# A selective-scan and convolution kernel: the scan's decays exponentiated and multiplied in place in PSUM, its states kept in SBUF

## Chip, cores and metric

The kernel runs on one core of one Trainium2 chip. The metric is device time in microseconds (us) of one execution, median of the runs shown. All data are fp32.

## What is computed

Two layers on an input of 4 images x 256 channels x 64 x 64. The first is a bidirectional selective scan over channel groups: each pixel's 256 channels are 8 tokens of 32 channels, projected to 64 inner channels with 16 states each. Cut to what matters:

```python
xz = xf @ W_in;  xp, z = xz[..., :DIN], xz[..., DIN:]
xs = concat([xp, xp[:, ::-1]])               # forward and backward
dts, Bs, Cs = split(xs @ W_x)
delta = softplus(dts @ W_dt + 2 * b_dt)
def step(h, (d, u, B, C)):                   # 8 tokens
    dA = exp(d[:, :, None] * A)
    h = dA * h + (d * u)[:, :, None] * B[:, None, :]
    return h, einsum('bdn,bn->bd', h, C)
y = y1 + y2[:, ::-1] + skips;  y = y * gelu(z);  y = y @ W_out
x = x + group_norm(y)
```

The second layer is two snake-convolution blocks (3x3 convolutions, tanh offsets, bilinear samples, group norms, SiLU) on the result. The change is in the first layer.

## The kernel before

Images are worked off one after the other (`one_image`). An image's scan has 16 tiles of 256 pixels; a tile has 4 slots v = 0 to 3, one for each pair of 128 pixels s and half h of the inner channels (`following`). A slot has 128 pixels on the partitions and, along the free dimension, 8 tokens x 16 states x 32 channels. Tokens come in 4 pairs p: one of the forward and one of the backward scan, 1024 elements together (`pair`). So the slot's recurrence is a chain over pairs 1, 2, 3 and back over 3, 2, 1, 0. `walk` runs the slots, tiles 2 to 13 as a hardware loop over two tiles. Each engine has its own program in written order; semaphores join them.

What each engine does in slot v:

- **TensorE** forms the exponents of slot v+1, d times A, in 4 rounds r of two 512-wide matmuls on 32 rows (L496, `ROUNDS` = pairs 1, 2, 3, 0) into the one buffer `p_dec`, and sums slot v-1's states over n into `p_y` with an identity (L506, 16 matmuls of 256 columns in four groups, `sums`), with two for the shares (L509) and two for the skip (L512). Between these stand the next tile's projections, transposes and outputs (`misc`).
- **ScalarE** exponentiates each round from `p_dec` to the SBUF buffer `dec` (L861), two slots deep, and copies with Identity: the first inputs of a slot into PSUM (`first_inputs`, L868), and three of the running states from PSUM to SBUF (`keep`, L877, L880, L883). Softplus, Gelu and evictions of the next tile come between.
- **VectorE** runs the chain in `states` (L1194 to L1232), 16 operations of 1024 elements, with the running state in the PSUM halves a and b of `p_du`: multiply by the decay, add the input, and where the scan comes back, add the backward state to the forward one that `keep` stored in `hs` (L1218, L1225, L1230). Besides: `shares` (L1130, L1132, L1134; twice a tile), `gate` (L1143), `deltas` (L1151 to L1162; once a tile, in slot 2 behind the ninth operation) and `tile_stats` (L1168).
- **GpSimd** waits until slot v-1's chain is complete, then multiplies that slot's states by C in place (`times_c`, L395, 4 operations of 1024) and forms the inputs delta u B of slot v+1 (`inputs`, L402, 4 operations of 1024) into `g`, two slots deep.

The chain's state halves and the order of rounds are all there is in the way of a plan:

```python
par = v % 2
a, b = p_du[:, 2 * par:2 * par + 2, :], p_du[:, 2 - 2 * par:4 - 2 * par, :]
d, gs, to = dec[:, par, :, :], g[:, par, :, :], hs[:, par, :, :]
```

Of the kernel before, what the change touches and what calls it, by code (L numbers as in the profile page):

```python
# [5 lines left out]
def two_layer_program(nc, w, out):  # L6
# [19 lines left out]
    ARENA = 38704  # L26
# [5 lines left out]
    with ctx:  # L32
# [16 lines left out]
        a_log = sb("a_log", [P, HALVES, N])  # L49
        mask = sb("mask", [P, D])  # L50
# [12 lines left out]
        same4 = sb("same4", [P, P])  # L63
# [89 lines left out]
        p_dec = ps("p_dec", [P, 2, 512])  # L153
        p_du = ps("p_du", [P, 4, 512])
# [13 lines left out]
        g_in = sem("g_in")  # L168
        chain = sem("chain")
        kept = sem("kept")  # L170
# [3 lines left out]
        cb_step = sem("cb_step")  # L174
        cb_ok = sem("cb_ok")
        soft_act = sem("soft_act")
        soft_vec = sem("soft_vec")
        delta_ok = sem("delta_ok")
        stat0 = sem("stat0")
# [48 lines left out]
        MID = FIRST | {"inner0": 8, "inner1": 9, "dts": 10, "dto0": 11, "back1": 12, "out": 13}  # L228
        LAST = {"back1": 8, "out": 9, "back0": 10}
        TAIL = {"back1": -2, "out": -1}  # L230
        OPS = 16
# [7 lines left out]
        ROUNDS = (1, 2, 3, 0)  # L239
# [43 lines left out]

        def order(t, c):

            return t[:, 0::2, :] if c == 0 else t[:, 7::-2, :]
# [33 lines left out]
        def grid(a):  # L320
# [5 lines left out]
                   (same64, "same64"), (gn0, "gn"), (c1_off, "off1"), (same4, "same4"), (v1, "v1"), (v2, "v2"), (off_b, "off_b"))  # L326
# [55 lines left out]
        def _(pool):  # L382
# [4 lines left out]
            def times_c(T, v):  # L387

                buf, s = (T.buf, (v - 1) // 2) if v else (1 - T.buf, 1)
                par = (v + 1) % 2  # L390
                for r in range(4):
                    ns = slice(4 * r, 4 * r + 4)
                    part = hs[:, par, :, :].rearrange("p t (n d) -> p t n d", d=D)[:, :, ns, :]
# [10 lines left out]

            def slot(T, v):

                pool.wait_ge(chain, T.at(4 * OPS, OPS * v + OPS))
                if not (T.first and v == 0):
                    times_c(T, v)
                if not (T.last and v == 3):  # L410
                    if v == 3:
                        pool.wait_ge(misc_free, T.use("dut1") + 2)
                    inputs(*following(T, v))

            def one_image(image):
                T = lead_of(image)
# [13 lines left out]
        def _(pe):  # L430
# [68 lines left out]
            def sums(T, v, r):  # L499
# [14 lines left out]
                if r == 3:  # L514
                    i.then_inc(y_done, 1)
# [7 lines left out]
            def slot(T, v):  # L523
# [5 lines left out]
                if behind:  # L529
                    before_sums(T, v)  # L530
# [1028 lines left out]
```

## Time and profile before

| | |
|---|---|
| median of 3 runs | 9515.26 us (9512.32 to 9516.22) |
| profiled execution | 9514.73 us, span 9512.9 us |
| busy: TensorE, VectorE, ScalarE, GpSimd | 81%, 74%, 41%, 40% of the span |
| mean granted TensorE clock | 0.844 |
| DMA | 75.39 MB, 8 GB/s |

The time is the program's from start to end; the span is that of the profiled execution from its first to its last instruction. A busy share is an average over two stages that differ (scan and convolutions, four times each), so the stages are read apart. A granted clock of 1.00 means 2.4 GHz for TensorE, and 0.50 means 1.2 GHz.

### The profile page before, as it was taken

What the parts mean: (1) busy time and instruction counts of PE and PEld (TensorE: products, weight loads), DVE (VectorE), ACT (ScalarE), POOL (GpSimd) and SP (SyncE); (2) the same over time, 40 slices, a digit from 0 to 9 for tenths busy, and PEclk for the clock granted to TensorE, in tenths of its full rate; (3) what the DMA queues carried; (4) which work ended last, traced back from release to release, by engine and by line L of the source; (5) the groups of instructions that cost most, each with busy time, mean ns of one, the idle gap of its engine ahead of it and who ended that gap; (6) DMA issues with size and microseconds to landing.
All of it is one profiled execution on the core that took longest, in us unless ns stands there. A gap on an engine that the chain in (4) does not pass through costs nothing. (4 is left out here: it accounts for less than half of the span.)

```text
span 9512.9 us, 79836 instructions
## 1 busy us (share of the span) xinstructions
PE 7699.4 (81%) x23600; PEld 4112.1 (43%) x23600; DVE 7065.1 (74%) x7230; ACT 3878.0 (41%) x4771; POOL 3852.1 (40%) x2054
## 2 busy tenths in 40 slices
PE   6777777799777777779977777777997777777899
PEld 3444444344344444434434444443443444444344
DVE  6888889742798888974278888897427988988741
ACT  4455444112544544411255454441124554554112
POOL 4655556000465555600046555560004655665000
PEclk7787787899778778789977877788997887887999
DMA  0000000000000000000000000000000000000000
GB/s 9 4 2 2 2 4 0 32 8 16 7 4 2 2 2 4 0 32 8 16 7 4 2 2 3 3 0 32 8 16 7 4 2 2 3 2 0 32 8 18
DMA packets 30923, 75.39 MB, mean 8 GB/s; under 512 B 3024, under 2 KB 20312, under 8 KB 28632
## 3 DMA queue, kind: packets, MB, share of 16 engines
q1 hardware_dynamic: 30680, 72.72, 2.1%
q8 instruction: 83, 1.36, 0.1%
q14 instruction: 160, 1.31, 0.1%
HBM read 55.94 MB, written 16.78 MB: 8 GB/s over the span
## 5 line engine op out<-in xcount | busy, mean ns | idle before, releaser
L395 POOL TENSOR_TENSOR arena<-arena 128x1024 f32<-128x1024 f32 x1024 | 1930.9, 1917 | 2754.5 <-DVE arena L1232 2754.5
L402 POOL TENSOR_TENSOR arena<-arena 128x1024 f32<-128x1024 f32 x1024 | 1923.2, 1909 | 2203.7 <-ACT arena L840 2203.7
L506 PE MATMUL p_y<-arena,ident 128*128 128x256 f32 x8192 | 2387.8, 438 | 59.5 <-POOL arena L395 59.5
L496 PE MATMUL p_dec<-amat,arena 32*128 32x512 f32 x4096 | 1499.9, 816 | 1129.0 <-ACT arena L861 1129.0
L506 PEld LDWEIGHTS p_y<-arena,ident 128*128 128x128 f32 x8192 | 1693.4, 219 | 1093.2 <-issue 793.7
L861 ACT ACTIVATE arena<-p_dec 128x1024 f32<-128x1024 f32 x1024 | 1046.5, 1022 | 819.4 <-PE p_dec L496 639.5
L496 PEld LDWEIGHTS p_dec<-amat,arena 32*128 32x128 f32 x4096 | 384.2, 229 | 1769.2 <-ACT arena L861 1469.5
L1404 DVE TENSOR_TENSOR arena<-arena,img 128x512 f32<-128x512 f32 x64 | 44.1, 692 | 735.8 <-ACT arena L1026 735.8
L877 ACT ACTIVATE arena<-p_du 128x1024 f32<-128x1024 f32 x256 | 262.2, 1024 | 781.1 <-DVE p_du L1200 781.1
L1218 DVE TENSOR_TENSOR arena<-arena,p_du 128x1024 f32<-128x1024 f32 x256 | 312.5, 1221 | 306.3 <-ACT arena L883 303.7
L697 PE MATMUL p_dec<-arena 128*128 (+1 forms) x1152 | 500.9, 592 | 3.4 <-ACT arena L1000 2.6
L659 PE MATMUL p_dec<-img,arena 128*128 (+1 forms) x1152 | 500.1, 592 | 0.0
L1194 DVE TENSOR_TENSOR p_du<-arena,p_du 128x1024 f32<-128x1024 f32 x256 | 313.0, 1223 | 203.0 <-ACT p_du L868 203.0
L1361 DVE COPY arena<-arena x32 | 13.7, 429 | 489.6 <-ACT arena L995 489.6
L697 PEld LDWEIGHTS p_dec<-arena 128*128 128x128 f32 x1152 | 217.0, 189 | 279.6 <-issue 279.6
L659 PEld LDWEIGHTS p_dec<-img,arena 128*128 128x128 f32 x1152 | 217.3, 189 | 275.2 <-issue 274.9
L880 ACT ACTIVATE arena<-p_du 128x1024 f32<-128x1024 f32 x256 | 262.2, 1024 | 155.7 <-DVE p_du L1207 155.7
L1207 DVE TENSOR_TENSOR p_du<-arena,p_du 128x1024 f32<-128x1024 f32 x256 | 314.6, 1229 | 10.4
L1213 DVE TENSOR_TENSOR p_du<-arena,p_du 128x1024 f32<-128x1024 f32 x256 | 314.6, 1229 | 10.3 <-DVE p_du L1210 0.5
L1210 DVE TENSOR_TENSOR p_du<-arena,p_du 128x1024 f32<-128x1024 f32 x256 | 314.6, 1229 | 10.0
L1200 DVE TENSOR_TENSOR p_du<-arena,p_du 128x1024 f32<-128x1024 f32 x256 | 314.6, 1229 | 9.9
L1203 DVE TENSOR_TENSOR p_du<-arena,p_du 128x1024 f32<-128x1024 f32 x256 | 314.6, 1229 | 10.0
(165 smaller groups left out, 12393.0 us busy)
## 6 DMA issues: line engine op xcount, KB each, us to landing
xt<-in_x SPq DMA_DIRECT2D x64, 256.0 KB, 2.7
arena<-in_x SPq DMA_DIRECT2D x4, 4096.0 KB, 19.8
out<-arena SPq DMA_DIRECT2D x32, 512.0 KB, 2.8
arena<-in_block SPq DMA_DIRECT2D x4, 3280.0 KB, 10.5
arena<-in_block SPq DMA_DIRECT2D x4, 1920.0 KB, 7.5
c_off<-in_off SPq DMA_DIRECT2D x1, 288.0 KB
w_in_x<-in_W_in_x SPq DMA_DIRECT2D x1, 128.0 KB
w_in_z<-in_W_in_z SPq DMA_DIRECT2D x1, 128.0 KB
```

The source lines that it names most:

```text
L395: tt(part, part, c_rep, ALU.mult).then_inc(w_ready, 1)
L402: tt(pair(g[:, h, :, :], p).rearrange("p t (n d) -> p t n d", d=D), u_rep, b_rep, ALU.mult).then_inc(g_done, 1)
L496: i = mm(p_dec[:, n, :], delta[buf][ch, h, at:at + PX], amat[ch, h, :, :], start=True, stop=True)
L506: i = mm(yh, ident[:], hs[:, par, :, n * D:(n + 1) * D], start=n == 0, stop=n == N - 1)
L659: i = mm(p_dec[:, k, :], c1_conv[:, c, tap, :], img[:, c, rows(rb, tap // 3), tap % 3:tap % 3 + W], start=c == 0 and tap == 0, stop=c == C ...
L697: i = mm(p_dec[:, m, :], c2_conv[:, tap, P * m:P * m + P], hz[:, rows(rb, tap // 3), tap % 3:tap % 3 + W], start=tap == 0, stop=tap == 8)
L861: fn(pair(dec[:, more % 2, :, :], ROUNDS[r]), p_dec[:], ACT.Exp).then_inc(exp_done, 1)
L1200: tt(a, pair(d, 2), b, ALU.mult).then_inc(chain, 1)
L1203: tt(a, pair(gs, 2), a, ALU.add).then_inc(chain, 1)
L1207: tt(b[:, 1::-1, :], pair(d, 3), a, ALU.mult).then_inc(chain, 1)
L1210: tt(b, pair(gs, 3)[:, 1::-1, :], b, ALU.add).then_inc(chain, 1)
L1213: tt(a, pair(d, 3), b, ALU.mult).then_inc(chain, 1)
```

## The change

The SBUF buffer `dec` and the two semaphores for ScalarE's copies go. The six PSUM banks of `p_dec` and `p_du` become three buffers of two banks, `p_x`. A slot now has 6 rounds of exponents instead of 4, since pairs 2 and 1 are formed twice, once for each direction. TensorE writes a round into a buffer, ScalarE exponentiates it in place there, and VectorE multiplies it in place by the state, which it reads from SBUF; it then adds the input and writes the new state to `hs` or, on the way back, over the input in `g`. So each buffer must be consumed before TensorE may fill it again: `FREE` says after how many operations of the chain.

`states` has 14 operations instead of 16. The additions of the backward state for pairs 3 and 2 move to GpSimd (`add_late`), which also takes the products of `shares`; VectorE keeps one `tensor_reduce` per tile for them. `hs` holds four slots. The sums over n are 512 wide, for two slots at once, in 8 parts of two matmuls spread over two slots. Gelu acts once per tile on SBUF in slot 0, where ScalarE had two of it on PSUM in slot 3. ScalarE's softplus comes in three parts. `gate` and `tile_stats` stand one slot later. The matrix `same4` is loaded with the weights of block 1 (6688 columns instead of 6560) instead of by a DMA of its own; `a_log` and `mask` lie in `hs` at the start.

```diff
+        p_x = ps("p_x", [P, 3, 2, 512])
+        p_six = p_x[:].rearrange("p k b n -> p (k b) n")
+        p_dec, p_du = p_six[:, 0:2, :], p_six[:, 2:6, :]
...
-        OPS = 16
+        OPS = 14
...
-        ROUNDS = (1, 2, 3, 0)
+        ROUNDS = (1, 2, 3, 2, 1, 0)
+        FREE = (10, 13, 14, 18, 20, 22)
+        RDS = 6
...
+        def buffer(v, r):
+            par = v % 2
+            return p_x[:, (par, 1 - par, 2, 1 - par, par, 2)[r], :, :]
... GpSimd
             def times_c(T, v):
-                par = (v + 1) % 2
+                pool.wait_ge(added, T.at(8, 2 * v + 2))
+                pool.wait_ge(chain, T.at(4 * OPS, OPS * v + OPS))
...
+            def add_late(T, v):
+                for n, p in enumerate((3, 2)):
+                    pool.wait_ge(chain, T.at(4 * OPS, OPS * v + OPS + 8 + 2 * n))
+                    to = pair(hs[:, v, :, :], p)
+                    tt(to, to, pair(g[:, v % 2, :, :], p), ALU.add).then_inc(added, 1)
...
+                if v == 2:
+                    shares(T)
+                add_late(T, v)
... TensorE
-            def exponents(T, more, buf, s, h, r):
-                pe.wait_ge(exp_done, T.at(16, 4 * more + r + 1))
+            def exponents(T, v, buf, s, h, r):
+                pe.wait_ge(chain, T.at(4 * OPS, OPS * v + FREE[r]))
...
+            def sums(T, v, part):
+                s = 0 if v == 2 else 1
+                pe.wait_ge(w_ready, T.at(16, 4 * v - 4 + part // 2 + 1))
+                for n in range(2 * part, 2 * part + 2):
+                    i = mm(p_y[:], ident[:], hs[:, 2 * s:2 * s + 2, :, n * D:(n + 1) * D], start=False, stop=n == N - 1)
... ScalarE
+            def exponents(T, v, r):
+                act.wait_ge(dec_mm, T.at(4 * RDS, RDS * v + r + 1))
+                fn(buffer(v, r), buffer(v, r), ACT.Exp).then_inc(exp_done, 1)
... VectorE, the chain after
+                tt(x[0], x[0], pair(gs, 0), ALU.mult).then_inc(chain, 1)
+                tt(pair(to, 1), x[0], pair(gs, 1), ALU.add).then_inc(chain, 1)
+                tt(x[1], x[1], pair(to, 1), ALU.mult).then_inc(chain, 1)
+                tt(pair(to, 2), x[1], pair(gs, 2), ALU.add).then_inc(chain, 1)
+                tt(turned, x[2], pair(to, 2), ALU.mult).then_inc(chain, 1)
+                tt(pair(to, 3), turned, pair(gs, 3), ALU.add).then_inc(chain, 1)
+                tt(x[2], x[2], pair(to, 3)[:, 1::-1, :], ALU.mult).then_inc(chain, 1)
+                tt(pair(gs, 3), x[2], pair(gs, 3), ALU.add).then_inc(chain, 1)
+                if v == 2 and not T.last:
+                    deltas(T, 1 - T.buf, 1)
+                tt(x[3], x[3], pair(gs, 3), ALU.mult).then_inc(chain, 1)
+                tt(pair(gs, 2), x[3], pair(gs, 2), ALU.add).then_inc(chain, 1)
+                tt(x[4], x[4], pair(gs, 2), ALU.mult).then_inc(chain, 1)
+                tt(pair(to, 1), x[4], pair(to, 1), ALU.add).then_inc(chain, 1)
+                tt(pair(gs, 1), x[4], pair(gs, 1), ALU.add).then_inc(chain, 1)
+                tt(pair(to, 0), x[5], pair(gs, 1), ALU.mult).then_inc(chain, 1)
```

(The chain is shown without its waits; the lines of three dots with a word name the engine that follows.)

**The order on GpSimd** (`arena` is the SBUF block that holds g, hs, B, C and delta u). In a slot of the loop before, times_c (L395), which waits for the chain, and inputs (L402):

```order
L395 TENSOR_TENSOR arena<-arena 128x8x128 [waits chain]
L395 TENSOR_TENSOR arena<-arena 128x8x128 x3
L402 TENSOR_TENSOR arena<-arena 128x1024 x4
L407 REGISTER_ALU
L395 TENSOR_TENSOR arena<-arena 128x8x128 [waits chain]
```

Slot 2 of the change, with times_c now L409 and inputs L416:

```order
L409 TENSOR_TENSOR arena<-arena 128x8x128 [waits chain]
L409 TENSOR_TENSOR arena<-arena 128x8x128 x3
L416 TENSOR_TENSOR arena<-arena 128x1024 x4
L436 REGISTER_ALU
L437 ISA [waits cb_sum]
L439 TENSOR_TENSOR arena<-arena 128x256 [waits y_done]
L439 TENSOR_TENSOR arena<-arena 128x256
L422 REGISTER_ALU
L424 TENSOR_TENSOR arena<-arena 128x1024 [waits chain]
```

Behind the eight operations of before stand, in this slot, the products of the shares (L439), and in every slot two additions (L424), each waiting for a place in the middle of the same slot's chain.

**The order on TensorE** at the start of slot 0 in the loop. Before, exponents of the next slot (L496) ahead of the sums (L506, with L509 and L512):

```order
L496 MATMUL p_dec<-amat,arena 128x512 [waits exp_done]
L496 MATMUL p_dec<-amat,arena 128x512
L503 REGISTER_ALU
L506 MATMUL p_y<-arena,ident 128x256 [waits w_ready]
L509 MATMUL p_y<-arena,ident 128x64 x2
L512 MATMUL p_y<-skip,arena 128x4x32 x2
L506 MATMUL p_y<-arena,ident 128x256 x3
```

The change, with exponents now L537, skips L548 and sums L555:

```order
L537 MATMUL p_x<-amat,arena 128x512 [waits chain]
L537 MATMUL p_x<-amat,arena 128x512
L543 REGISTER_ALU
L548 MATMUL p_y<-skip,arena 128x4x32 [waits y_out]
L548 MATMUL p_y<-skip,arena 128x4x32 x3
L553 ISA
L555 MATMUL p_y<-arena,ident 128x512 [waits w_ready]
L555 MATMUL p_y<-arena,ident 128x512
L533 REGISTER_ALU
L537 MATMUL p_x<-amat,arena 128x512 [waits chain]
L537 MATMUL p_x<-amat,arena 128x512
```

The rounds now wait for VectorE's chain instead of ScalarE's last exponential, and belong to the running slot; round 3 of a slot stands behind the first part of the sums, which waits for GpSimd.

## Rows read from the trace of the kernel before

**Rows 1.** Windows: image 1's scan, convolutions. Length, busy PE/PEld/DVE/ACT/POOL, clock, DMA share, GB/s.

```profile
2440.00:4073.00 1633.00, 1247.37 (x4322) 736.25 (x4321) 1448.85 (x1268) 799.00 (x945) 943.75 (x503) 0.79 0.01 3
4073.00:4815.00 742.00, 677.29 (x1582) 292.16 (x1580) 317.69 (x536) 169.74 (x247) 17.30 (x10) 0.96 0.05 19
```

**Rows 2.** Timeline, VectorE, image 1's first and last slot: start, length, what.

```profile
2440.09 1.23 DVE L1194 TENSOR_TENSOR p_du<-arena,p_du 128x1024 f32<-128x1024 f32 x1 [15.74 <-ACT p_du L868]
2441.36 1.23 DVE L1197 TENSOR_TENSOR p_du<-arena,p_du 128x1024 f32<-128x1024 f32 x1
...
2457.51 1.22 DVE L1230 TENSOR_TENSOR arena<-arena,p_du 128x1024 f32<-128x1024 f32 x1
2458.65 1.21 DVE L1232 TENSOR_TENSOR arena<-arena,p_du 128x1024 f32<-128x1024 f32 x1
...
4047.31 0.68 DVE L1143 TENSOR_TENSOR arena<-arena,p_misc 128x512 f32<-128x512 f32 x1
4047.91 1.22 DVE L1194 TENSOR_TENSOR p_du<-arena,p_du 128x1024 f32<-128x1024 f32 x1
```

**Rows 3.** Waits, whole span: engine and line, waited for; us, times, longest.

```profile
DVE arena L1218 <- ACT arena L883: 303.7, 187, 3.3
...
DVE p_du L1194 <- ACT p_du L868: 203.0, 68, 15.7
...
DVE arena L1143 <- PE p_misc L479: 176.8, 60, 14.6
```

**Rows 4.** Timeline of VectorE around one `deltas` (slot 2 of a tile, image 0).

```profile
329.48 0.68 DVE L1151 TENSOR_SCALAR arena<-arena 128x1024 f32<-128x1024 f32 x1
...
335.04 1.22 DVE L1162 TENSOR_TENSOR arena<-arena 128x1024 f32<-128x1024 f32 x1
336.19 1.22 DVE L1221 TENSOR_TENSOR p_du<-arena,p_du 128x1024 f32<-128x1024 f32 x1
```

**Rows 5.** Timeline of GpSimd over slot 2 of that tile.

```profile
309.81 7.56 POOL L395 TENSOR_TENSOR arena<-arena 128x1024 f32<-128x1024 f32 x4 [9.42 <-DVE arena L1232]
317.34 7.51 POOL L402 TENSOR_TENSOR arena<-arena 128x1024 f32<-128x1024 f32 x4
344.79 7.52 POOL L395 TENSOR_TENSOR arena<-arena 128x1024 f32<-128x1024 f32 x4 [19.95 <-DVE arena L1232]
```

**Rows 6.** Timeline of VectorE while GpSimd's row at 309.81 runs.

```profile
310.31 1.46 DVE L1130 TENSOR_TENSOR arena<-arena 128x32 f32<-128x32 f32 x1
311.80 0.19 DVE L1132 TENSOR_REDUCE arena<-arena 128x2 f32<-128x32 f32 x1
312.02 1.71 DVE L1134 TENSOR_TENSOR arena<-arena 128x128 f32<-128x128 f32 x1
```

**Rows 7.** Lines by form, whole span: busy us, mean ns; idle before, releaser.

```profile
L861 ACT ACTIVATE arena<-p_dec 128x1024 f32<-128x1024 f32 x1024 | 1046.5, 1022 | 819.4 <-PE p_dec L496 639.5 <-DVE arena L1232 178.3
...
L868 ACT ACTIVATE p_du<-arena 128x1024 f32<-128x1024 f32 x256 | 261.5, 1022 | 124.3 <-DVE p_du L1226 124.3
...
L1134 DVE TENSOR_TENSOR arena<-arena 128x128 f32<-128x128 f32 x128 | 222.6, 1739 | 4.5
```

**Rows 8.** Timeline of TensorE, image 0: each matmul is two instructions.

```profile
299.71 1.88 PE L487 MATMUL p_misc<-arena,w_out 128*128 128x512 f32 x4
...
318.09 2.07 PE L496 MATMUL p_dec<-amat,arena 32*128 32x512 f32 x4 [9.07 <-ACT arena L861]
320.10 1.22 PE L506 MATMUL p_y<-arena,ident 128*128 128x256 f32 x2
...
325.10 1.13 PE L496 MATMUL p_dec<-amat,arena 32*128 32x512 f32 x4
326.16 1.99 PE L506 MATMUL p_y<-arena,ident 128*128 128x256 f32 x8
```

**Rows 9.** Windows around those two rounds of exponents: granted clock.

```profile
318.00:320.10 2.10, 2.01 (x5) 0.51 (x5) 2.03 (x3) 0.44 (x2) 2.10 (x2) 0.50 0.00 0
325.10:326.10 1.00, 1.00 (x5) 0.30 (x4) 0.88 (x1) 0.00 (x0) 0.00 (x0) 1.00 0.00 0
```

More of the change, by code:

```diff
@@ new lines, in slot @@
+                exponents(T, v, *here, 2)
+                if v == 3 and not T.last:
+                    turn_du(T, 0)
+                if v == 1 and not T.last:
+                    step_sizes_out(T, 0)
+                if behind:
+                    if v == even:
+                        skips(T, v)
+                    sums(T, even, first)
+                if v == 3 and not T.last:
+                    turn_du(T, 1)
+                if v == 2 and not T.first:
+                    outputs(T)
@@ new lines, in slot @@
+                exponents(T, v, *here, 3)
+                if v == 0 and not T.last:
+                    pe.wait_ge(x_in[nb], T.at(8, 16 if nb else 24))
+                    inner(T, nb, 0)
+                if v == 1 and not T.last:
+                    step_sizes_out(T, 1)
+                if behind:
+                    sums(T, even, first + 1)
+                exponents(T, v, *here, 4)
+                if v == 0 and not T.last:
+                    inner(T, nb, 1)
+                if v == 2 and not T.last:
+                    b_and_c(T, nb)
@@ new lines, in slot @@
+                if behind:
+                    sums(T, even, first + 2)
+                exponents(T, v, *here, 5)
+                if ahead:
+                    exponents(T, v + 1, *there, 0)
+                if v == 0 and not T.last:
+                    step_sizes(T, nb)
+                if v % 2 and behind:
+                    sums(T, even, 7)
+                if ahead:
+                    exponents(T, v + 1, *there, 1)
+                if v % 2 == 0 and behind:
+                    sums(T, even, 3)
@@ L564, in begin @@
+                if v == 1 and not T.first:
+                    turn_y(T, v, 1)
+                if v == 3:
+                    turn_y(T, v, 0)
+                if v == 3 and not T.last:
+                    gates(T, nb, 0)
+                    gates(T, nb, 1)
             def begin(T, n):
@@ L586, in tail @@
             def tail(T):
-                before_sums(T, 0)
-                for r in range(4):
-                    sums(T, 0, r)
+                skips(T, 0)
+                for part in range(8):
+                    sums(T, 0, part)
                 turn_y(T, 0, 1)
@@ L887, in slot @@
                 ahead = not (T.last and v == 3)
-                for r in range(3):
-                    if ahead:
-                        exponents(T, v + 1, r)
-                    keep(T, v, r + 1)
+                exponents(T, v, 2)
+                if v == 0:
+                    gelu(T)
+                if not T.last:
+                    if v == 1:
+                        soft_in(T, nb, 0)
+                    if v == 2:
+                        softplus(T, 1, 2)
+                    if v == 3:
+                        turn_du(T, nb, 0)
+                        turn_du(T, nb, 1)
+                if v == 2 and not T.first:
+                    outputs(T)
+                exponents(T, v, 3)
                 if not T.last:
```

308 lines of the change are left out of this document (120 added, 188 removed).

## The prediction

> **What bounds the kernel now.** I read the windows by stage first. Image 1 spends 1633 us in its scan and 742 us in the convolutions [rows 1]. In the scan VectorE is busy for 1448.85 us, 89%, TensorE 76%, GpSimd 58%, ScalarE 49%; in the convolutions TensorE leads, at 91%, and the change does no work there. So the time to predict is that of 4 x 64 = 256 slots, and VectorE's in-order stream is the first candidate for the bound. Its timeline gives the slot: the first chain operation of image 1's first slot starts at 2440.09, that of its 64th at 4047.91 [rows 2], so a slot takes 1607.82 / 63 = 25.52 us and a tile of four 102.1 us.
>
> The same timeline shows what a chain costs by itself. An operation starts 1.26 to 1.27 us after the one it depends on, and 1.14 us after one it does not depend on (2457.51 to 2458.65). The first slot, which nothing held, ran 18.56 us from its first to its last start; with three independent steps of 1.14 its twelve dependent ones are 1.262 us each. Sixteen operations are thus 19.7 us of the 25.5. The view of waits names much of the rest: 303.7 us on `keep`'s last copy and 203.0 us on the slot's first inputs, both ScalarE's, 506.7 us in all or 2.0 us a slot, and 176.8 us on the transpose ahead of `gate` [rows 3]. `deltas` adds 6.71 us a tile (329.48 to 336.19) [rows 4]. The shares are short instructions that take long [rows 6]; they matter below.
>
> **The change, per tile of four slots.**
>
> *The chain.* 14 operations, of which one step is independent: 13 x 1.262 + 1.14 = 17.55 us a slot, 70.2 us a tile. Each still has one PSUM and one SBUF input, as all of today's have, and both destinations occur today, so today's steps hold.
>
> *What stays on VectorE.* `deltas` 6.7 us; two `gate` at 0.60 us (4047.31 to 4047.91) [rows 2], 1.2 us; two statistics, 0.8 us, an estimate from 256 elements at `gate`'s pace plus its share of a start; one reduction, 0.3 us, by 0.19 us for a quarter of its elements [rows 6]. Together 9.0 us.
>
> *Contention with GpSimd: the wait that the change adds.* At 309.81 GpSimd begins four operations, 7.56 us, so the first ends at about 311.70 [rows 5]. L1130, 32 elements with two SBUF inputs, starts at 310.31 and ends at 311.77, with that operation; L1132, one input, takes 0.19 us inside the second; L1134, 128 elements and two SBUF inputs, takes 1.71 us and ends at 313.73, just behind the second [rows 6]. Its mean over 128 is 1739 ns [rows 7], for work of perhaps 0.3 us. A VectorE operation with two SBUF inputs waits out the GpSimd operation in progress. The five such operations of `deltas` escape this today: GpSimd is done at 324.85 and starts again at 344.79 [rows 5], and `deltas` lies at 329.48 to 336.19. After the change it does not. In slot 2 `deltas` begins after eight operations, about 10.1 us in; GpSimd, which starts at the slot's begin or, trailing, some 2 us later, has 15.0 us of its old eight operations, then the shares' products and the first late addition. All of `deltas` falls into that. I take the two engines to alternate: each of the five waits for one operation of 1.88 us (7.51 / 4), save where it meets the short products of the shares (256 elements, a quarter, 0.5 us): three full, two short, 6.6 us. L1151 has one SBUF input and no row shows it beside GpSimd: 0 to 1.9 us, taken as 0.9, the middle. Together 7.5 us a tile; the ends are 0 (GpSimd yields) and six full operations, 11.3. The page "SBUF — State Buffer" of the Trainium skill, section "Who interferes with whom", lets such an operation contend with any GpSimd instruction that reads SBUF, and counts a one-input operation like L1151 in its two-port mode too. By that, L1151 is charged a whole operation, 1 us a tile more and 64 us in all; the trace agrees for the two-input ones (1.71 us).
>
> *Left of the waits.* The copies are gone, and with them 506.7 us; what is late next is a round of exponents. A buffer is free again 3 to 5 chain operations before its next content is needed, 3.66 us at the least (round 1: operation 13 of one slot to operation 3 of the next). A round on TensorE is 1.13 us at the granted clock 1.00, 2.07 us at 0.50 [rows 8, 9]; the exponential 1.02 us, whether it writes SBUF or PSUM [rows 7], so I take 1.02 from PSUM to PSUM. That is 2.2 or 3.1 us: it fits, barely at 0.50, and a part of the sums ahead of it (two 512-wide matmuls, 1.88 us) [rows 8] uses up the rest. In slots 0 and 2 such a part waits for GpSimd's first product, with round 3 queued behind it; Gelu's and logarithm's table loads stand there on ScalarE too. I take 0.3 us a slot for rounds, 1.2 us a tile, between 0 and one late round (below), and 0.8 us for `gate`, under a third of its 176.8 / 64 = 2.8 us of today, since it stands a slot further from its transpose: 2.0 us.
>
> *GpSimd.* Per tile 8 groups of four at 7.53 us, 60.2; eight additions of 1024 elements; small products, 1.9 by their elements; and 6 us in which `deltas` holds it. An addition of two whole operands has no row: today's operations all repeat one operand. Below by the same 1.9 us, above by twice that, as if the repeated operand were free. I take 1.9, the nearest row. Sum 83.3 us, or 98.5 at the upper end. The page "GPSIMD Engine Reference", section "Elementwise — side-by-side cycle accounting", gives 4497 ns for an fp32 addition of 2048 elements, half of which is an estimate of 2.25 us: GpSimd would take 86 us, still under VectorE's sum, and the time would stay.
>
> *TensorE.* 24 rounds at 1.06 us (325.10 to 326.16), 25.4; sums, 32 matmuls of 512 at 0.94 (half of 1.88), 30.1; ten other 512-wide ones 9.4; the rest, by columns, 8.5 [rows 8]. 73 us at clock 1.00, 147 at 0.50. Before, rounds were 17.0 and sums 31.8 (16 groups at 1.99): it gains 7 us of work. Covered as long as the clock holds.
>
> *ScalarE and DMA.* Six exponentials a slot for four plus four copies, 2 us less a slot; the Gelu moves, its table loads stay. `same4`'s 128 columns make block 1's load 2% longer, beside the reload of the image. Nothing.
>
> *Sum.* 70.2 + 9.0 + 7.5 + 2.0 = 88.7 us a tile against 102.1: 13.4 us saved, times 64 tiles, 858 us. The profiled execution took 9514.7 us, which is within 0.6 us of the median 9515.26: 9514.7 - 858 = 8657 us. GpSimd's 83 and TensorE's 73 to 147 stand close behind.
>
> **Rivals.**
>
> *No contention* (12%). If GpSimd lets `deltas` through, the 7.5 us go: 9514.7 - 64 x 20.9 = 8177 us. For it: no row shows two long operations meeting. Against it: 128 waits at L1134 of 1.7 us.
>
> *The ring of buffers runs late* (18%). At 0.50 a round with its exponential, 3.1 us, behind a part of the sums at double, 3.8 us, is 1.8 us later than four operations allow (5.05 us). If one round a slot comes 1.4 us late, since some run at 1.00, a tile takes 94.3 us: 9514.7 - 64 x 7.8 = 9015 us. For it: the clock is 0.79 in the scan [rows 1], and the loop TensorE, ScalarE, VectorE has no spare buffer. Against it: fewer idle gaps should let the clock rise.
>
> *GpSimd becomes the bound* (7%). Additions at 3.0 us make 92.1 us a tile, 8875 us; at 3.8 us, 98.5 us and 9284 us. It decides from 2.6 us an addition on.
>
> *TensorE at the low clock: slower than before* (5%). TensorE exceeds today's 102.1 us a tile if 39% of its work (102.1 / 73.4 - 1) runs at 0.50 with no other engine's time beside it. With half the work there it needs 110 us: 9514.7 + 64 x 8 = 10027 us. For it: every round now waits for VectorE's chain, and gaps came before low clocks (9.07 us idle ahead of the round at 318.09) [rows 8]. Against it: such a gap of 9 us has no place left, since rounds come every few operations.
>
> **How the numbers follow.** The forecast has 58%; its own range, with contention from 5 to 10 us and other waits from 0 to 3 us a tile, is 8370 to 8880. The likeliest case gives 8657 us. To leave out no more than 2 in 10 the range goes up to 9060, over the late ring and the lighter half of GpSimd's case, and down to 8300, where part of the contention is gone; outside stay most of "no contention", GpSimd's upper end and the low clock. A change of 0.2%, 19 us, is about what a measurement of this kernel can tell from none. All cases but the last are faster by more: 94% faster; 1% within 0.2%; 5% slower.
>
> **What would show it.** In the new profile: 14 chain steps at 1.26 us on VectorE; slots 0, 1 and 3 of 18 to 20 us and slot 2 of about 33; the five `deltas` operations at about 3 us each, with GpSimd busy around them; GpSimd busy for over 85% of the scan; granted clock of the scan above 0.79. Wrong would be: `deltas` at 1.22 us an operation; VectorE waiting for exponentials by more than 3 us a tile; additions on GpSimd far from 1.9 us; or a scan clock below 0.7.

## The result and the profile after

The changed kernel takes 8719.05 us (median of 4 runs, 8714.91 to 8724.41), the kernel before on the same chip 9515.15 us: a ratio of 0.9164, with a 95% interval from 0.9148 to 0.918. The profiled execution took 8714.91 us, so 799.8 us less than the profiled one before, where 858 were forecast: 12.5 us a tile for 13.4.

The page of the changed kernel: span and busy time of each engine.

```profile
span 8713.1 us, 75134 instructions
...
PE 7483.1 (86%) x20784; PEld 2959.5 (34%) x20784; DVE 6574.0 (75%) x6398; ACT 3431.7 (39%) x4323; POOL 5475.6 (63%) x2822
```

Windows of image 1, scan and convolutions, as in [rows 1], and then four consecutive slots, from slot 3 of one tile to slot 2 of the next (length, busy time of PE, PEld, DVE, ACT, POOL, granted clock, DMA share, GB/s).

```profile
2218.00:3655.00 1437.00, 1196.66 (x3629) 449.42 (x3628) 1323.89 (x1062) 694.10 (x840) 1358.56 (x699) 0.87 0.01 3
3655.00:4391.00 736.00, 674.36 (x1570) 290.29 (x1570) 315.94 (x534) 163.12 (x240) 8.06 (x7) 0.97 0.05 20
...
2287.40:2308.40 21.00, 19.90 (x61) 7.34 (x59) 17.88 (x16) 8.84 (x13) 19.68 (x12) 0.87 0.00 1
2308.40:2326.30 17.90, 17.21 (x56) 6.02 (x56) 17.09 (x15) 11.32 (x13) 17.74 (x10) 1.00 0.05 15
2326.30:2345.10 18.80, 18.03 (x62) 6.50 (x58) 17.67 (x15) 14.13 (x18) 18.64 (x11) 1.00 0.00 1
2345.10:2377.70 32.60, 19.53 (x64) 8.08 (x60) 32.12 (x23) 10.01 (x11) 30.13 (x15) 0.80 0.00 1
sum 90.30, PE 74.67 PEld 27.93 DVE 84.76 ACT 44.31 POOL 86.20; mean PE 18.67 PEld 6.98 DVE 21.19 ACT 11.08 POOL 21.55
```

The gain is in the scan. Its slots take 18.9, 18.8, 31.7 and 21.1 us (0 to 3, means over the inner tiles, which are all but the first and last of each image), 90.5 us a tile, and from the first chain operation of an image to that of its 64th slot the four images take 5667.5 us where they took 6417.7: 750.2 of the 799.8 us, or 11.9 us a tile where 13.4 were forecast. The other 49.6 us lie ahead of the first image's stretch (16.4) and between the images' stretches (34.8, less 1.6 lost behind the last); the forecast had no term for them, so in part its total came near by luck. VectorE and GpSimd are now both busy for over 90% of the scan. Slot 2, which holds `deltas`, is the long one, as forecast. This is one of them in VectorE's timeline (start, length, what, and in brackets an idle time ahead of it):

```profile
2355.10 1.79 DVE L1189 TENSOR_SCALAR arena<-arena 128x1024 f32<-128x1024 f32 x1
2356.81 2.92 DVE L1190 SCALAR_TENSOR_TENSOR arena<-arena 128x1024 f32<-128x1024 f32 x1
2359.66 2.93 DVE L1193 SCALAR_TENSOR_TENSOR arena<-arena 128x1024 f32<-128x1024 f32 x1
2362.62 2.81 DVE L1195 SCALAR_TENSOR_TENSOR arena<-arena 128x1024 f32<-128x1024 f32 x1
2365.47 2.81 DVE L1197 SCALAR_TENSOR_TENSOR arena<-arena,logc 128x1024 f32<-128x1024 f32 x1
2368.31 1.52 DVE L1200 TENSOR_TENSOR arena<-arena 128x1024 f32<-128x1024 f32 x1
2369.75 1.22 DVE L1258 TENSOR_TENSOR p_x<-p_x,arena 128x1024 f32<-128x1024 f32 x1
...
2381.50 1.22 DVE L1243 TENSOR_TENSOR arena<-p_x,arena 128x1024 f32<-128x1024 f32 x1
2383.92 1.23 DVE L1246 TENSOR_TENSOR p_x<-p_x,arena 128x1024 f32<-128x1024 f32 x1 [1.20 <-ACT p_x L920]
```

GpSimd's timeline over the same stretch:

```profile
2348.82 7.53 POOL L409 TENSOR_TENSOR arena<-arena 128x1024 f32<-128x1024 f32 x4 [0.16 <-POOL arena L424]
2356.29 10.90 POOL L416 TENSOR_TENSOR arena<-arena 128x1024 f32<-128x1024 f32 x4
2367.16 3.14 POOL L439 TENSOR_TENSOR arena<-arena 128x256 f32<-128x256 f32 x2
2370.26 4.65 POOL L424 TENSOR_TENSOR arena<-arena 128x1024 f32<-128x1024 f32 x2
```

`deltas` lies at 2355.10 to 2369.75, 14.7 us for 6.7 [rows 4], wholly beside GpSimd, and both pay: GpSimd's four input products take 10.90 us for 7.51 [rows 5]. From the lines by form, the means over the whole span (count, busy us, mean ns):

```profile
L1193 DVE SCALAR_TENSOR_TENSOR arena<-arena 128x1024 f32<-128x1024 f32 x64 | 180.4, 2819 | 0.0
L1190 DVE SCALAR_TENSOR_TENSOR arena<-arena 128x1024 f32<-128x1024 f32 x64 | 180.4, 2819 | 0.0
L1195 DVE SCALAR_TENSOR_TENSOR arena<-arena 128x1024 f32<-128x1024 f32 x64 | 171.2, 2676 | 2.2
L1197 DVE SCALAR_TENSOR_TENSOR arena<-arena,logc 128x1024 f32<-128x1024 f32 x64 | 131.1, 2048 | 2.3
L1200 DVE TENSOR_TENSOR arena<-arena 128x1024 f32<-128x1024 f32 x64 | 99.4, 1553 | 2.2
L1189 DVE TENSOR_SCALAR arena<-arena 128x1024 f32<-128x1024 f32 x64 | 95.7, 1496 | 50.5 <-ACT arena L890 50.5
...
L424 POOL TENSOR_TENSOR arena<-arena 128x1024 f32<-128x1024 f32 x512 | 1229.0, 2421 | 23.0 <-DVE arena L1260 17.0 <-DVE arena L1253 6.0
```

The six operations add up to 13.4 us. GpSimd's late additions (L424) take 2.42 us in the mean, 4.65 / 2 = 2.33 where only chain operations run beside them, not the 1.9 that was taken.

Then VectorE's waits, whole span (us in all, times, longest):

```profile
DVE arena L1181 <- PE p_misc L520: 140.4, 123, 17.4
DVE p_x L1246 <- ACT p_x L920: 108.4, 78, 3.1
DVE p_x L1231 <- issue: 50.6, 20, 2.8
DVE p_x L1263 <- ACT p_x L920: 43.9, 102, 1.3
DVE p_x L1258 <- ACT p_x L920: 32.2, 31, 4.3
```

TensorE's timeline behind that `deltas`:

```profile
2372.28 2.08 PE L537 MATMUL p_x<-amat,arena 32*128 32x512 f32 x4 [7.33 <-DVE arena L1260]
2375.94 2.08 PE L537 MATMUL p_x<-amat,arena 32*128 32x512 f32 x4 [1.58 <-DVE arena L1266]
2377.95 3.74 PE L555 MATMUL p_y<-arena,ident 128*128 128x512 f32 x4
2381.61 1.13 PE L537 MATMUL p_x<-amat,arena 32*128 32x512 f32 x4
```

Windows of these stretches (the granted clock is the number behind the five engines):

```profile
2372.28:2381.60 9.32, 7.74 (x12) 2.18 (x12) 9.15 (x10) 2.02 (x2) 7.01 (x5) 0.50 0.00 1
2381.61:2390.50 8.89, 8.89 (x32) 3.72 (x32) 7.52 (x7) 4.18 (x7) 8.09 (x7) 1.00 0.01 2
```

The chain stands still during `deltas`, so no buffer comes free and TensorE idles for 7.33 us. Behind that gap its granted clock is 0.50 (1.2 GHz) for 9.3 us: two rounds of exponents at 2.08 us and a part of the sums at 3.74 us stand ahead of round 2 of slot 3, and VectorE waits for that round at L1246. For such a gap the prediction had seen no place.

### The profile page after: what moved, and what is told of

It is laid out like the page before. It is cut to its first block and busy times, and to the rows that moved or that the text cites. A ratio compares the mean times of both kernels' runs of the same rounds, so it can differ in the third digit from the quotient of the medians.

```text
span 8713.1 us, 75134 instructions
## 1 busy us (share of the span) xinstructions
PE 7483.1 (86%) x20784; PEld 2959.5 (34%) x20784; DVE 6574.0 (75%) x6398; ACT 3431.7 (39%) x4323; POOL 5475.6 (63%) x2822
## 5 line engine op out<-in xcount | busy, mean ns | idle before, releaser
L920 ACT ACTIVATE p_x<-p_x 128x1024 f32<-128x1024 f32 x1536 | 1529.7, 1006 | 2202.1 <-PE p_x L537 2200.5
L555 PE MATMUL p_y<-arena,ident 128*128 128x512 f32 x4096 | 2218.8, 669 | 179.7 <-POOL arena L409 179.5
L537 PE MATMUL p_x<-amat,arena 32*128 32x512 f32 x6144 | 1712.6, 704 | 687.8 <-DVE arena L1260 464.6
L416 POOL TENSOR_TENSOR arena<-arena 128x1024 f32<-128x1024 f32 x1024 | 2093.9, 2079 | 69.2 <-ACT arena L902 67.9
L409 POOL TENSOR_TENSOR arena<-arena 128x1024 f32<-128x1024 f32 x1024 | 1926.6, 1914 | 233.6 <-DVE arena L1269 206.6
L424 POOL TENSOR_TENSOR arena<-arena 128x1024 f32<-128x1024 f32 x512 | 1229.0, 2421 | 23.0 <-DVE arena L1260 17.0
L555 PEld LDWEIGHTS p_y<-arena,ident 128*128 128x128 f32 x4096 | 777.6, 208 | 1356.3 <-issue 1084.3
L537 PEld LDWEIGHTS p_x<-amat,arena 32*128 32x128 f32 x6144 | 458.2, 199 | 1736.1 <-DVE arena L1260 550.9
L755 PE MATMUL p_x<-arena 128*128 (+1 forms) x1152 | 500.9, 592 | 3.4 <-ACT arena L1044 2.6
L717 PE MATMUL p_x<-img,arena 128*128 (+1 forms) x1152 | 500.1, 592 | 0.0
L1246 DVE TENSOR_TENSOR p_x<-p_x,arena 128x1024 f32<-128x1024 f32 x256 | 315.4, 1232 | 117.7 <-ACT p_x L920 108.4
L1231 DVE TENSOR_TENSOR p_x<-p_x,arena 128x1024 f32<-128x1024 f32 x256 | 313.7, 1225 | 74.8 <-issue 50.6
L1263 DVE TENSOR_TENSOR p_x<-p_x,arena 128x1024 f32<-128x1024 f32 x256 | 315.4, 1232 | 50.2 <-ACT p_x L920 43.9
L1258 DVE TENSOR_TENSOR p_x<-p_x,arena 128x1024 f32<-128x1024 f32 x256 | 314.6, 1229 | 38.9 <-ACT p_x L920 32.2
L1269 DVE TENSOR_TENSOR arena<-p_x,arena 128x1024 f32<-128x1024 f32 x256 | 313.4, 1224 | 18.2 <-ACT p_x L920 9.6
L1240 DVE TENSOR_TENSOR p_x<-p_x,arena 128x1024 f32<-128x1024 f32 x256 | 315.4, 1232 | 9.9
L1251 DVE TENSOR_TENSOR p_x<-p_x,arena 128x1024 f32<-128x1024 f32 x256 | 315.4, 1232 | 8.8
L1237 DVE TENSOR_TENSOR arena<-p_x,arena 128x1024 f32<-128x1024 f32 x256 | 313.4, 1224 | 11.2 <-POOL arena L416 1.2
```

Source lines behind the costliest of these rows:

```text
L409: tt(part, part, c_rep, ALU.mult).then_inc(w_ready, 1)
L416: tt(pair(g[:, h, :, :], p).rearrange("p t (n d) -> p t n d", d=D), u_rep, b_rep, ALU.mult).then_inc(g_done, 1)
L424: tt(to, to, pair(g[:, v % 2, :, :], p), ALU.add).then_inc(added, 1)
L537: i = mm(to[:, n, :], delta[buf][ch, h, at:at + PX], amat[ch, h, :, :], start=True, stop=True)
L555: i = mm(p_y[:], ident[:], hs[:, 2 * s:2 * s + 2, :, n * D:(n + 1) * D], start=False, stop=n == N - 1)
L717: i = mm(p_dec[:, k, :], c1_conv[:, c, tap, :], img[:, c, rows(rb, tap // 3), tap % 3:tap % 3 + W], start=c == 0 and tap == 0, stop=c == C ...
```

## The experiments

Three theories were put against each other. **A**, the prediction's: VectorE's in-order stream sets the tile's time, made longer by GpSimd's operations beside `deltas`. **B**: GpSimd sets it. **C**: TensorE, with its low clock behind the gap, makes slots late. Each run edits the changed kernel. Ratios below are to the kernel before, with 95% intervals; the changed kernel has 0.9164. Times of slots are means over the inner tiles, as above.

**Which engine sets the time.** One operation is made twice, on VectorE and then on GpSimd.

```diff
-        OPS = 14
-        FREE = (10, 13, 14, 18, 20, 22)
+        OPS = 15
+        FREE = (10, 13, 15, 19, 21, 23)
...
                 tt(pair(to, 0), x[5], pair(gs, 1), ALU.mult).then_inc(chain, 1)
+                done(14)
+                tt(pair(to, 0), x[5], pair(gs, 1), ALU.mult).then_inc(chain, 1)
```

> Step 14 of every slot is done twice, with the same operands (one VectorE operation of about 1.26 us more in each of the four slots; the output is the reference's). Theory A, the prediction's: VectorE's instructions in their order set the time of a tile, and GpSimd, 86.2 busy of 90.3 us, is only next: 4 x 1.26 = 5.0 us a tile, 64 tiles, 323 us more, 9040 (8960 to 9120). Theory B: GpSimd sets it: the step hides, 8720 to 8800. Theory C: what counts is the low clock of TensorE behind the deltas (slot 3 at 21.1 against 18.9): slot 3 swallows its share, three slots pay, 242 us more, 8960.

9015.68 us, 0.9479 (0.9463 to 0.9495): 297 us more than the changed kernel, for 328.1 us more of busy VectorE (6902.1 - 6574.0). The total lies in A's range, and 56 us above C's. A's working, 1.26 us in each slot, does not hold: slots 0 to 2 are longer by 3.2, 0.5 and 1.7 us, and slot 3 is 0.8 us shorter. There VectorE's wait for round 2 falls from 1.1 to 0.1 us, so slot 3 swallows its share, as C said. In slot 0 VectorE's waits for exponentials rise from 1.4 to 3.3 us, at a mean granted clock of 0.84 for 0.93.

```diff
+                pool.wait_ge(g_done, before)
+                tt(pair(g[:, h, :, :], 3)[:, 0, :].rearrange("p (n d) -> p n d", d=D), u_rep[:, 0, :, :], b_rep[:, 0, :, :],
+                   ALU.mult).then_inc(g_done, 1)
```

> GpSimd makes one token of its last input product twice in each slot (half of an L416 operation, about 1.0 us; the output is the reference's). Theory A: 4.0 us a tile go into the 4 us that GpSimd has to spare: 8720, at most 8800 where it meets the deltas. Theory B, GpSimd sets the time: 4 x 1.0 x 64 = 256 us more, 8975 (8930 to 9050). Theory C: as A, 8720.

8825.97 us, 0.9279 (0.9263 to 0.9294): 107 us more for 263.3 us more of busy GpSimd (5738.9 - 5475.6), and above A's 8800. Slots 0, 1 and 3 change by about 0.1 us at most; the whole cost is in slot 2, which goes from 31.7 to 33.3 us. The last two operations of `deltas`, which took 2048 and 1553 ns, are the longer ones:

```profile
L1200 DVE SCALAR_TENSOR_TENSOR arena<-arena,logc 128x1024 f32<-128x1024 f32 x64 | 173.0, 2704 | 2.3
L1203 DVE TENSOR_TENSOR arena<-arena 128x1024 f32<-128x1024 f32 x64 | 149.2, 2331 | 2.2
```

VectorE is busy for 96.6 us more (6670.6 - 6574.0), nearly the 107. So GpSimd's extra work hides in three slots, and in slot 2 it costs time by keeping more of `deltas` in contention. Per microsecond of work the two runs cost 0.91 on VectorE and 0.41 on GpSimd, but both are net figures of unlike slots. A's order of the two engines holds; its working by slots does not.

**deltas as memsets.**

```diff
-                nc.vector.tensor_scalar(sp_e[:], sp_e[:], SMALL, None, ALU.min).then_inc(soft_vec, 1)
...
-                tt(du[:], delta[buf][:], u[buf][:], ALU.mult).then_inc(delta_ok, 1)
+                nc.vector.memset(delta[buf][:], 0.01).then_inc(soft_vec, 1)
...
+                nc.vector.memset(du[:], 0.01).then_inc(delta_ok, 1)
```

> The six deltas operations of slot 2 are replaced by memsets (one of the whole delta, one of the whole du, four of one column): delta is a constant, and softplus and the product with u are left out. They hold VectorE 13.4 us a tile now. Theory A: with them gone VectorE would need some 74 us and GpSimd, whose operations beside them are no longer held up (4 x 0.97), some 82: GpSimd becomes the bound, 84 to 86 a tile, 8300 to 8440. Theory B: only the 4 us that GpSimd gains: 8460 or more. Theory C: slot 3 falls from 21.1 to 18.9 and slot 2 by the deltas, 11 to 13 us a tile, 7880 to 8020.

8133.16 us, 0.8548 (0.8534 to 0.8563): 586 us less, 9.2 us a tile, more than A and less than C gave. GpSimd is the floor there, as A had it: 267.44 busy of 270.00 us in windows of the scan. A's 82 us for it was too much (5151.4 / 64 = 80.5).

```profile
2130.00:2400.00 270.00, 234.85 (x764) 89.48 (x765) 237.39 (x220) 143.37 (x179) 267.44 (x149) 0.95 0.01 4
```

**Is it GpSimd that makes deltas long?** GpSimd waits until `deltas` is done before it makes the next slot's inputs.

```diff
             def slot(T, v):
...
+                if v == 2 and not T.last:
+                    pool.wait_ge(delta_ok, T.at(1, 2))
                 if not (T.last and v == 3):
                     inputs(*following(T, v))
```

> In slot 2 GpSimd waits for the end of deltas before it makes slot 3's inputs, so that no GpSimd operation but the products with C runs beside deltas; the output is the reference's. If the longer deltas are due to GpSimd's operations beside them, they fall back to 1.22 us (0.69 for the first), 6.5 us a tile. Theory A: GpSimd loses some 7 to 10 us by standing idle and makes up part of it in its waits and its four undisturbed inputs (4 us): 8560 to 8720. Theory B, GpSimd sets the time: it idles, 8 x 64 less 4 x 64, 256 us more: 8970. Rival to the mechanism: deltas are slow by themselves at this place (their operands, not GpSimd): they stay at 2.8 us, and the time is 9100 or more.

8577.05 us, 0.9012 (0.8997 to 0.9027), 142 us less. Its lines by form:

```profile
L1192 DVE SCALAR_TENSOR_TENSOR arena<-arena 128x1024 f32<-128x1024 f32 x64 | 105.1, 1643 | 0.0
L1191 DVE TENSOR_SCALAR arena<-arena 128x1024 f32<-128x1024 f32 x64 | 81.0, 1265 | 50.5 <-ACT arena L892 50.5
L1195 DVE SCALAR_TENSOR_TENSOR arena<-arena 128x1024 f32<-128x1024 f32 x64 | 77.7, 1214 | 0.0
```

GpSimd's timeline over one of its slots 2:

```profile
2317.38 7.52 POOL L409 TENSOR_TENSOR arena<-arena 128x1024 f32<-128x1024 f32 x4 [0.16 <-POOL arena L424]
2333.20 7.51 POOL L416 TENSOR_TENSOR arena<-arena 128x1024 f32<-128x1024 f32 x4 [8.30 <-DVE arena L1202]
```

The first two still meet the end of the products with C; the other four fall to between 1.21 and 1.29 us, and the input products to 7.51. So the contention is shown, for both engines, and it is worth more than an idle GpSimd: it stands still for 8.30 us here, and the time still falls. Slot 2 falls from 31.7 to 25.8 us. Most of that is lost again in slot 0, which rises from 18.9 to 22.7 us: VectorE waits there for exponentials for 5.2 us instead of 1.4, at a mean granted clock of 0.84 for 0.93. What lowers the clock there is not shown.

**The same six operations, spread.** One behind each of the chain's operations 6 to 11, instead of a block behind operation 8 (the expectation counts them as steps 5 to 10).

```diff
                 tt(pair(to, 3), turned, pair(gs, 3), ALU.add).then_inc(chain, 1)
+                part(0)
...
+                part(1)
...
-                if v == 2 and not T.last:
-                    deltas(T, 1 - T.buf, 1)
+                part(2)
...
```

> The six deltas operations stand one by one behind steps 5 to 10 of slot 2 instead of in one block behind step 8; nothing else changes, and the output is the reference's. Theory A: each of them still runs beside GpSimd, the sum of VectorE's work is the same, 8720 (8660 to 8760). Theory B: the same, GpSimd's work is the same: 8720. Theory C: TensorE has no gap of 12 us any more, the clock does not fall behind it, slot 3 falls from 21.1 to about 18.9: 2.2 x 64 = 141 us less, 8580 (8540 to 8630).

8521.31 us, 0.896 (0.8945 to 0.8975): 198 us less. C's 8580 is nearest, but the result lies below its range too, and its reason is wrong: slot 3 stays at 21.25 us, and slot 2 falls from 31.7 to 28.6. A's fixed price was wrong too, as VectorE's timeline shows:

```profile
2314.53 1.79 DVE L1196 SCALAR_TENSOR_TENSOR arena<-arena 128x1024 f32<-128x1024 f32 x1
2316.24 1.22 DVE L1269 TENSOR_TENSOR p_x<-p_x,arena 128x1024 f32<-128x1024 f32 x1
2317.38 1.79 DVE L1199 SCALAR_TENSOR_TENSOR arena<-arena 128x1024 f32<-128x1024 f32 x1
```

Such an operation of `deltas` now takes 1.79 us, not 2.9. In the block each begins as the one ahead of it ends, which is also when GpSimd, held up until then, gets to work on its next operation; so it waits for nearly the whole of that, 1.73 to 1.84 us by the ends of GpSimd's rows (1.84 for the operation at 2356.81: GpSimd's row ends at 2358.65). Behind a chain step, which has an operand in PSUM and runs its 1.22 us beside GpSimd, GpSimd's operation is well on its way, and the wait is 0.71 us (2314.53 to 2315.24). The six fall from 13.4 to 11.0 us. The page "SBUF — State Buffer" of the Trainium skill, section "Who interferes with whom", says of the two engines that the one that issues first holds the shared ports for its whole instruction and the other waits; the trace agrees, with 1.79 us where 0.71 us of an operation was left and 2.8 to 2.9 where nearly all was.

**The late additions on VectorE** (undoing that part of the change).

```diff
-        OPS = 14
+        OPS = 16
...
-        FREE = (10, 13, 14, 18, 20, 22)
+        FREE = (12, 15, 16, 20, 22, 25)
...
-                add_late(T, v)
...
+                tt(pair(to, 3), x[2], pair(to, 3), ALU.add).then_inc(chain, 1)
...
+                tt(pair(to, 2), x[3], pair(to, 2), ALU.add).then_inc(chain, 1)
```

> Undoes one part of the change: both late additions of every slot are VectorE's again, from PSUM, 16 operations a slot; GpSimd has none (left out: one share of the input for pairs 2 and 3 in the output). Theory A: VectorE has 8 x 1.26 = 10.1 us a tile more, and less contention as GpSimd is further ahead, 2 to 4 us: 6 to 8 us a tile, 9100 to 9230. Theory B, GpSimd sets the time: its 19 us less let the tile fall to VectorE's pace, 16 x 1.26 x 4 + 9 + 4 = 94: 8900 to 8960.

9047.65 us, 0.9508 (0.9492 to 0.9524), between the two ranges, so neither working holds: 329 us dearer than on GpSimd, 5.1 us a tile. That part of the change earns its place.

**TensorE behind the gap.** The last part of slot 2's sums goes ahead of round 1 of slot 3.

```diff
+                if v == 2:
+                    sums(T, even, 3)
                 if ahead:
                     exponents(T, v + 1, *there, 1)
-                if v % 2 == 0 and behind:
+                if v == 0 and behind:
                     sums(T, even, 3)
```

> One edit to the changed kernel: in slot 2 TensorE makes the last part of the state sums (four 512-wide matmuls) ahead of round 1 of slot 3 instead of behind it, so in the gap in which it waits for the deltas; the output is the reference's. Theory C, slot 3 loses about 2 us because TensorE comes out of the gap at the lower clock, with a round and these sums (3.74 us) ahead of round 2: round 2 is on time, slot 3 falls from 21.1 to about 19.1, 64 x 2 = 128 us less, 8590 (8560 to 8620). Theory A, VectorE and GpSimd alone set the tile: what slot 3 gains is lost again in slot 2 or on GpSimd, 8690 to 8725.

8614.0 us, 0.9052 (0.9037 to 0.9068): 105 us less, most of C's 128, without touching VectorE or GpSimd. The expectation had the place wrong: the long gap lies ahead of round 0, so the sums still run behind it, at the low clock, but ahead of round 1, where TensorE waits anyway. VectorE's wait at round 2 falls from 108.4 to 18.0 us. Slot 3 falls to 20.04 us, and slot 0, which nobody had forecast, from 18.9 to 17.9; slot 2 rises from 31.7 to 32.1. The windows show the clock's part in slot 0. Two slots 0 of the changed kernel, two tiles in a row:

```profile
2397.72:2415.61 17.89, 17.20 (x56) 6.01 (x56) 17.08 (x15) 11.32 (x13) 17.72 (x10) 1.00 0.06 15
...
2486.85:2509.28 22.43, 21.74 (x56) 7.72 (x56) 17.07 (x15) 11.43 (x13) 20.21 (x11) 0.77 0.04 12
```

Slot 3 of the reordered kernel and the slot 0 behind it:

```profile
2442.05:2461.88 19.83, 17.51 (x60) 6.39 (x59) 17.88 (x18) 8.85 (x13) 19.75 (x12) 0.95 0.00 1
2461.88:2479.77 17.89, 17.20 (x56) 6.00 (x56) 17.08 (x15) 11.33 (x13) 17.73 (x11) 1.00 0.05 15
```

The same slot 0, with the same work, takes 17.89 us at a granted clock of 1.00 and 22.43 at 0.77. Of the 56 slots 0 of the inner tiles 19 lie below 0.9 in the changed kernel, and 1 with the reordering. Part of what a long slot 0 loses seems to come back: in the changed kernel the slots 2 behind the nine of 22.4 us take 30.9 us in the mean, those behind the 37 of 17.5 to 17.9 us 32.2.

**Busy through the gap.** The sums ahead of round 0, and zero-weight matmuls behind them.

```diff
+                if v == 2:
+                    sums(T, even, 3)
+                    for _ in range(8):
+                        mm(p_y[:], zeros[:], hs[:, 0:2, :, 0:D], start=False, stop=False)
                 if ahead:
                     exponents(T, v + 1, *there, 0)
```

> One edit to the changed kernel: in slot 2 TensorE makes the last part of the sums ahead of round 0 of slot 3, where its long gap lies (7.3 us, waiting for step 10 behind the deltas), and then eight 512-wide matmuls with weights of zero into the open sums, which add nothing to them (the output is the reference's; a zero tile takes room, so the shares of half 0 lie in another free buffer). Theory C, the low clock comes from this gap and falls on slots 3 and 0: with TensorE busy there the granted clock stays at 1.00, slot 3 goes to about 19.2 and slot 0 to 17.9 in every tile: 2.6 us a tile, 166 us less, 8550 (8500 to 8590). Theory A, VectorE and GpSimd alone set the tile: 8690 to 8730; if the clock falls all the same, eight matmuls of 0.94 us more only make round 0 later: 8720 to 8900.

8642.19 us, 0.9084 (0.9069 to 0.9099): better than the changed kernel, and 28 us worse than the reordering alone. In slots 0 to 3 the mean granted clock is 0.99, 1.00, 0.93 and 0.91, where the changed kernel has 0.93, 1.00, 0.78 and 0.89 and the reordering 1.00, 1.00, 0.79 and 0.98. So the zero matmuls raise the clock of slot 2, in which they run, but C's 1.00 in slot 3 is reached in few tiles only. Slot 0 goes to 17.9 us as C said, slot 3 to 19.8 for its 19.2. These are two slots 3 at 1.00:

```profile
2449.40:2468.32 18.92, 15.66 (x55) 5.95 (x51) 17.87 (x17) 8.33 (x13) 18.84 (x12) 1.00 0.00 0
...
2537.95:2559.34 21.39, 17.53 (x58) 6.49 (x54) 17.95 (x17) 8.93 (x14) 21.15 (x13) 1.00 0.00 1
```

VectorE's timeline at the second one's end:

```profile
2559.34 1.23 DVE L1236 TENSOR_TENSOR p_x<-p_x,arena 128x1024 f32<-128x1024 f32 x1 [2.48 <-issue]
```

Both run at 1.00, and still one takes 18.92 and the other 21.39 us. The second ends a pass of the loop over two tiles, and VectorE resumes there 2.48 us late, waiting for nothing that the profile shows. Slot 3's mean of 21.1 us in the changed kernel, where the same return took 50.6 us in 20 places (L1231), thus held a second term, which a higher clock did not give back here.

The inner tiles take 88.8 us with the zero matmuls as with the reordering. The 28 us are lost in the last tile of each image, which has no `deltas` and so no such gap: its slot 2 takes 28.5 us in the mean of the four images, with the reordering 21.0, and eight matmuls of 0.94 us are 7.5 us.

**The gains together.** Two further versions: the spread, with two late additions a tile moved to VectorE, straight from PSUM;

```diff
+                if v in (0, 1):
+                    tt(pair(to, 2), x[3], pair(to, 2), ALU.add).then_inc(kept, 1)
                 tt(pair(gs, 2), x[3], pair(gs, 2), ALU.add).then_inc(chain, 1)
```

> On top of the spread deltas, the addition of pair 2 in slots 0 and 1 moves from GpSimd to VectorE, which makes it straight from the decayed state in PSUM (2 x 1.26 us a tile more there, 2 x 2.38 less on GpSimd); two more tokens' shares make up for the input that it leaves out, so the output is the reference's. Theory A, VectorE sets the time: by the doubled step 1 us of VectorE cost 0.92 and by the doubled product 1 us of GpSimd 0.42, so 2.3 us dearer and 1.8 cheaper a tile: 8521 + 30 = 8550 (8500 to 8600). Theory B, with spread deltas GpSimd is the bound (85.5 busy of 87.2 us a tile): its 4.2 us less come back whole, 8521 - 270 = 8250 (8230 to 8330).

8486.02 us, 0.8918 (0.8903 to 0.8933): 35 us less than the spread alone, where A had 30 more, so it lies just under A's range, and B's 270 us did not come. And the spread with the reordered sums, without and with these additions:

> Both edits that paid: the deltas spread behind steps 5 to 10 of slot 2, and the last part of the sums ahead of round 1 of slot 3; the output is the reference's. If they act on different things (VectorE beside GpSimd, TensorE's gap), their gains add: 8521 - 105 = 8416 (8395 to 8440). If GpSimd is the floor once VectorE waits less (85.5 us busy of 87.2 a tile with spread deltas), only 1.7 us a tile can come: 8412 at the least, and more likely 8450 to 8500.

8504.87 us, 0.8935 (0.892 to 0.895), 16 us less than the spread alone, not 105; the intervals of the two overlap.

> All three: spread deltas, the additions of pair 2 in slots 0 and 1 on VectorE, and the last part of the sums in the gap; the output is the reference's. If the gains add: 8486 - 105 = 8381 (8360 to 8410). If GpSimd is the floor of the version without the moved additions, this one alone goes below it, by 60 us or more; if VectorE is, it is no better than that one.

8466.41 us, 0.8896 (0.8881 to 0.8911), 20 us less than without the reordering, again with overlapping intervals. The gains do not add. In the first of the two slot 3 gained 1.4 us a tile (21.25 to 19.85), and slot 0 lost 0.7 and slot 2 0.6: some of its slots 0 are again at the low clock, as this window shows:

```profile
2337.80:2360.23 22.43, 21.74 (x56) 7.75 (x56) 17.08 (x16) 11.43 (x13) 22.26 (x12) 0.77 0.04 12
```

Keeping TensorE busy in the gap of the last version as well,

> The same in the version with spread deltas and two moved additions (there with six zero matmuls, since its gap is 4.6 us; the output is the reference's). Theory C: slots 0 and 3 run at 1.00, 18.7 + 19.8 + 27.2 + 19.0 = 84.7 us a tile against 86.0: 80 us less, 8385 (8360 to 8420). If the clock falls all the same: 8466 to 8560.

gave 8482.23 us, 0.8919 (0.8904 to 0.8934): no gain. The mean granted clock of slot 2 rises from 0.85 to 0.96, and still 12 of the 56 slots 0 lie below 0.9. The gap in slot 2 is thus not the only source of the low clock in slot 0, and what puts it there stays open. The version with spread `deltas`, two additions on VectorE and reordered sums leaves nothing out and has the lowest median, 0.8896 against the changed kernel's 0.9164, 2.9% below it; it is not clear of the two at 0.892.

## Why the prediction was right, and where its steps missed

*The chain* held: steps 1.26 us apart, 14 a slot. No wait for a copy is left; that the copies' 2.0 us a slot went with them is read from the profile, and no run undoes the in-place buffers by themselves. *The sign and the slots* held: slots 0 and 1 at 18.9 and 18.8, slot 2 at 31.7 for about 33; slot 3, at 21.1, is outside the 18 to 20 forecast. The scan's granted clock rose from 0.79 to 0.87, so the rival of a slower kernel fell.

*Contention with GpSimd* was the right mechanism, 6.5 us a tile for 7.5: the five two-input operations waited for 5.7 us more than before instead of 6.6, the one-input L1151 (now L1189) for 0.8 where 0.9 was taken. They escaped when GpSimd waited, so the rival without contention fell. L1189 waited beside GpSimd, though it has one input. The page "SBUF — State Buffer" of the Trainium skill, section "Who interferes with whom", lets such a `tensor_scalar` contend in a two-port mode, and the trace agrees; the whole operation that was charged by it, 1.9 us, is more than the 0.8 of the mean and the 1.1 of the timeline (1.79 - 0.69).

*Left of the waits* failed, and by the point that it excluded: "such a gap of 9 us has no place left". `deltas`, stretched to 14.7 us, makes a gap of 7.33 us itself, and the low clock behind it. VectorE waited for exponentials 3.0 us a tile (215.2 us in all, less 21.1 at the images' starts) where 1.2 were taken; reordering TensorE alone gave 105 us. This is the late ring, at a third of that rival's price (1.8 us a tile over the forecast's sum instead of 94.3 - 88.7 = 5.6). The wait of `gate` was 1.1 us a tile for 0.8 (140.4 us less four of 17.4 at the images' ends). More than 3 us a tile for exponentials was one of the prediction's own signs of being wrong, and it was reached.

*A term was missing.* VectorE's return at the end of a pass of the loop, 50.6 us or 0.8 a tile. It was there before, at L1130, VectorE's first instruction of a new pass, and so in the 102.1 us a tile from which the forecast started; the sum for the change, built from operations, left it out. The kernel before shows it in its view of waits:

```profile
DVE arena L1130 <- issue: 20.3, 15, 1.7
```

With these four, 88.7 - 1.0 + 1.8 + 0.3 + 0.8 = 90.6 us, against 90.5 measured in the inner tiles. The waits other than contention were thus 4.9 us for 2.0, outside the 0 to 3 that the forecast's own range allowed them; the smaller contention made up for 1.0 of it, by luck.

*GpSimd* was mis-sized: additions at 2.42 us, busy 5475.6 / 64 = 85.6 us a tile for 83.3. The 6 us for which `deltas` holds it were about 3 (16 input products a tile at 2.08 us for 1.88), so two errors in part cancel. Additions far from 1.9 us were another of its signs of being wrong. The estimate of 2.25 us from the Trainium skill's page "GPSIMD Engine Reference" ("Elementwise — side-by-side cycle accounting") was the nearer one. Whether "the time would stay", no run shows: the doubled product cost time in slot 2 alone, beside `deltas`. GpSimd did not become the bound, which by the prediction's sum needed additions of 2.6 us: the doubled product hid in three slots of four.

## What to carry to other kernels

An operation with two SBUF inputs costs beside a busy GpSimd what is left of GpSimd's operation (0.71 us against 1.8 here), so place such operations one by one behind operations that read PSUM, not in a block. When an in-order engine pauses its chain for a long block, ask what the engines that feed it do meanwhile: here TensorE came out of its gap at the low clock, and moving ready work ahead of the next wait paid 105 us. Where two engines are both busy for over 90%, double an operation on each and read the cost slot by slot before trading work between them: here VectorE's 0.91 a microsecond was a gain in one slot against losses in the others, and GpSimd's 0.41 lay in one slot alone. Don't add up gains.

## What was not expected of the hardware

GpSimd pays as well as VectorE: its input products took 10.90 us for 7.51 beside `deltas`. An addition of two whole operands took it 2.33 us where a product with a repeated operand takes 1.91. A granted clock of 0.77 instead of 1.00 made one and the same slot 4.5 us longer. More work for TensorE (the zero matmuls) raised the clock of the slot in which it ran from 0.78 to 0.93, and saved nothing beyond the reordering: the inner tiles take 88.8 us with either.
